# Cross-attention in units of two tiles, with the order of scores, products and projections changed

## The edit

A unit is now two tiles. TensorE projects tile r wholly (24 matmuls), turns the keys of tile r-1, makes the first scores of tile r-2, adds the products of tiles r-4 and r-3 in one stretch, makes the second scores of r-2, turns the keys of r, and projects tile r+1 in two halves with the two rounds of scores of r-1 behind them. Turned keys go into bank 0 for odd tiles and bank 1 for even ones. Four probability buffers replace two (two lie in memory that later holds weights), four value buffers replace two, and the split keys have two buffers each. ScalarE and VectorE follow the new order; the loops and their first and last steps are rewritten.

```diff
@@ buffers
-        kt_hi = sb("kt_hi", [P, NG, P], f32r, attn)
-        kt_lo = sb("kt_lo", [P, NG, P], f32r, attn)
-        v_sb = [sb(f"v_sb{i}", [P, C], f32, attn) for i in range(2)]
-        probs = [sb(f"probs{i}", [P, HG, 2, TOK], f32, attn) for i in range(2)]
+        kt_hi = [sb(f"kt_hi{i}", [P, NG, P], f32r, attn) for i in range(2)]
+        kt_lo = [sb(f"kt_lo{i}", [P, NG, P], f32r, attn) for i in range(2)]
+        v_sb = [sb(f"v_sb{i}", [P, C], f32, attn) for i in range(4)]
+        probs = [early_probs, [sb(f"odd_probs{i}", [P, HG, 2, TOK], f32, attn) for i in range(2)]]
+        def turned_in(r):
+            return kv_ps[:, 1 - r % 2]
@@ ScalarE
             def sigmoid(it, r, half):
                 act.wait_ge(s_made, n_of(it, r, 2, half + 1))
-                act.wait_ge(av_made, n_of(it, r, 2, half + 1))
-                s.activation(probs[half][:], s_ps[:], ACT.Sigmoid).then_inc(probs_made, 1)
+                wait(act, av_made, n_of(it, r, 2, half - 1))
+                s.activation(probs[r % 2][half][:], s_ps[:], ACT.Sigmoid).then_inc(probs_made, 1)
-            def step(it, r, keys=True):
-                if not (is_first(it, r, 0) or is_first(it, r, 1)):
-                    sigmoid(it, r - 2, 1)
-                if keys:
-                    square(it, r)
-                if not is_first(it, r, 0):
-                    sigmoid(it, r - 1, 0)
+            def two_tiles(it, r):
+                square(it, r)
+                for half in range(2):
+                    sigmoid(it, r - 2, half)
+                square(it, r + 1)
+                for half in range(2):
+                    sigmoid(it, r - 1, half)
@@ VectorE
-            def step(it, r, keys=True, more=True):
-                copy_values(it, r - 1)
-                split_turned(it, r - 1)
-                if more:
-                    high_part(it, r + 1)
-                if keys:
-                    sum_squares(it, r)
-                    normalise(it, r)
+            def two_tiles(it, r):
+                normalise(it, r - 1)
+                high_part(it, r + 1)
+                sum_squares(it, r)
+                split_turned(it, r - 1)
+                normalise(it, r)
+                copy_values(it, r)
+                split_turned(it, r)
+                high_part(it, r + 2)
+                sum_squares(it, r + 1)
+                copy_values(it, r + 1)
@@ TensorE
-            def turn_keys(it, r):
+            def turn_keys(it, r, last=False):
                 pe.wait_ge(k_normed, n_of(it, r, 1, 1))
-                pe.wait_ge(v_copied, n_of(it, r, 1, 1))
+                if r % 2:
+                    pe.wait_ge(k_kept, n_of(it, r, 1, 1 if last else 2))
+                else:
+                    pe.wait_ge(v_copied, n_of(it, r, 1, 1))
-            def step(it, r, project_it=True):
-                if project_it:
-                    projection(it, r, 0, 6)
-                turn_keys(it, r - 1)
-                if project_it:
-                    projection(it, r, 6, 12)
-                if not too_early(it, r - 2):
-                    attend(it, r - 2, 0)
-                    attend(it, r - 2, 1)
-                scores(it, r - 1, 0)
-                if project_it:
-                    projection(it, r, 12, 24)
-                scores(it, r - 1, 1)
+            def two_tiles(it, r, attended=True):
+                projection(it, r, 0, 24)
+                turn_keys(it, r - 1)
+                scores(it, r - 2, 0)
+                for tile in (r - 4, r - 3) if attended else ():
+                    for half in range(2):
+                        attend(it, tile, half)
+                scores(it, r - 2, 1)
+                turn_keys(it, r)
+                projection(it, r + 1, 0, 12)
+                scores(it, r - 1, 0)
+                projection(it, r + 1, 12, 24)
+                scores(it, r - 1, 1)
```

More of the change, by code:

```diff
@@ L133, in perceiver_block @@
         setup.close()
+        first_slots = ExitStack()
+        early_probs = [sb(f"even_probs{i}", [P, HG, 2, TOK], f32, first_slots) for i in range(2)]
+        first_slots.close()
         w_hi, w_lo = [], []
@@ L179, in perceiver_block @@
         k_n = sb("k_n", [P, H, D], f32, attn)
-        kt_hi = sb("kt_hi", [P, NG, P], f32r, attn)
-        kt_lo = sb("kt_lo", [P, NG, P], f32r, attn)
-        v_sb = [sb(f"v_sb{i}", [P, C], f32, attn) for i in range(2)]
-        probs = [sb(f"probs{i}", [P, HG, 2, TOK], f32, attn) for i in range(2)]
-        zeros = probs[-1][:, 0].rearrange("p j t -> p (j t)")
+        kt_hi = [sb(f"kt_hi{i}", [P, NG, P], f32r, attn) for i in range(2)]
+        kt_lo = [sb(f"kt_lo{i}", [P, NG, P], f32r, attn) for i in range(2)]
+        v_sb = [sb(f"v_sb{i}", [P, C], f32, attn) for i in range(4)]
+        probs = [early_probs, [sb(f"odd_probs{i}", [P, HG, 2, TOK], f32, attn) for i in range(2)]]
+        zeros = probs[1][1][:, 0].rearrange("p j t -> p (j t)")
         psum_a = ExitStack()
@@ L441, in _ @@
             step(0, 1)
-            with pool.Fori(0, nq) as it:
-                for r in range(2, 6):
+            step(0, 2)
+            step(0, 3)
+            with pool.Fori(0, nq - 1) as it:
+                for r in range(4, 8):
                     step(it, r)
-            step(nq, 2)
-            step(nq, 3, last=True)
+            for r in range(4, 8):
+                step(nq - 1, r, last=(r == 7))
             pool.wait_ge(once("xn_made"), TT)
@@ L493, in square @@
                     .then_inc(k_kept, 1)
-            def step(it, r, keys=True):
-                if not (is_first(it, r, 0) or is_first(it, r, 1)):
-                    sigmoid(it, r - 2, 1)
-                if keys:
-                    square(it, r)
-                if not is_first(it, r, 0):
-                    sigmoid(it, r - 1, 0)
-            step(0, 0)
-            step(0, 1)
-            with act.Fori(0, nq) as it:
[L506 to L511, removed]
+            def two_tiles(it, r):
[5 more added lines that the diff above has]
+                    sigmoid(it, r - 1, half)
+            square(0, 0)
+            square(0, 1)
+            two_tiles(0, 2)
+            with act.Fori(0, nq) as it:
+                two_tiles(it, 4)
+                two_tiles(it, 6)
+            for half in range(2):
+                sigmoid(nq, 2, half)
+            for half in range(2):
+                sigmoid(nq, 3, half)
             act.wait_ge(av_made, 2 * (NKT + 1))
@@ L666, in high_part @@
             def high_part(it, r):
+                if isinstance(it, int) and 4 * it + r >= NKT:
+                    return
                 if isinstance(it, int):
@@ L677, in split_turned @@
                 dve.wait_ge(t_made, n_of(it, r, 1, 1))
-                wait(dve, s_made, n_of(it, r, 2))
-                turned = kv_ps[:, 1].rearrange("p (g k) -> p g k", g=NG)
-                v.tensor_copy(kt_hi[:], turned).then_inc(kt_hi_made, 1)
+                wait(dve, s_made, n_of(it, r, 2, -2))
+                turned = turned_in(r).rearrange("p (g k) -> p g k", g=NG)
+                hi, lo = kt_hi[r % 2][:], kt_lo[r % 2][:]
+                v.tensor_copy(hi, turned).then_inc(kt_hi_made, 1)
                 dve.wait_ge(kt_hi_made, n_of(it, r, 1, 1))
-                v.tensor_tensor(kt_lo[:], turned, kt_hi[:].bitcast(f32), ALU.subtract).then_inc(kt_lo_made, 1)
+                v.tensor_tensor(lo, turned, hi.bitcast(f32), ALU.subtract).then_inc(kt_lo_made, 1)
             def copy_values(it, r):
                 dve.wait_ge(v_made, n_of(it, r, 1, 1))
-                wait(dve, av_made, n_of(it, r, 2))
-                v.tensor_copy(v_sb[r % 2][:], kv_ps[:, 1]).then_inc(v_copied, 1)
+                wait(dve, av_made, n_of(it, r, 2, -4))
+                v.tensor_copy(v_sb[r % 4][:], kv_ps[:, 1]).then_inc(v_copied, 1)
             def sum_squares(it, r):
@@ L753, in _ @@
             normalise(0, 0)
[L756 to L762, removed]
+            copy_values(0, 0)
+            split_turned(0, 0)
+            high_part(0, 2)
+            sum_squares(0, 1)
+            copy_values(0, 1)
+            two_tiles(0, 2)
+            with dve.Fori(0, nq - 1) as it:
+                two_tiles(it, 4)
+                two_tiles(it, 6)
+            two_tiles(nq - 1, 4)
+            two_tiles(nq - 1, 6)
+            normalise(nq, 3)
+            split_turned(nq, 3)
             dve.wait_ge(av_made, 2 * (NKT + 1))
@@ L1051, in projection @@
                         wait(pe, k_kept, n_of(it, r))
+                        if r % 2:
+                            wait(pe, kt_lo_made, n_of(it, r, 1, -1))
                     if m == 12:
                         wait(pe, v_copied, n_of(it, r))
-                        wait(pe, kt_lo_made, n_of(it, r))
+                        if r % 2:
+                            wait(pe, kt_lo_made, n_of(it, r))
                     project(it, r, m // 12, m % 12 // 3, m % 3)
-            def turn_keys(it, r):
+            def turn_keys(it, r, last=False):
```

(54 more changed lines are left out.)

## What the kernel has to compute

```python
# x: 256 x 512, context: 25088 x 512, 16 heads of 32 columns
qh = heads(layernorm(x) @ Wq.T); kh = heads(context @ Wk.T); vh = heads(context @ Wv.T)
qh = layernorm(qh, gq, bq) * scale
kh = layernorm(kh, gk, bk)                       # over the 32 columns of each head
attn = sigmoid(einsum('bhqd,bhkd->bhqk', qh, kh))
x = x + einsum('bhqk,bhkd->bhqd', attn, vh) @ Wp.T + bp
x = x + linear_attention(layernorm(x))           # untouched
x = x + experts(layernorm(x))                    # untouched
```

## The kernel as it stood

| | |
|---|---|
| time, median of 3 runs | 3021.32 us (3021.06 to 3024.84) |
| the profiled execution's own time | 3023.51 us |
| its span | 3021.8 us |
| TensorE busy over the span | 98% |
| VectorE, ScalarE, GpSimd busy | 47%, 49%, 29% |
| TensorE busy from 1000 to 1600 us | 600.00 of 600.00 us |
| granted TensorE clock there | 1.00 |

### Its profile

One profiled execution on the slowest core, in us unless ns is written; L12 is line 12 of the kernel. 1 busy time (PEld: TensorE's weight loads), 2 busy tenths in 40 slices (PEclk: granted clock), 3 DMA queues, 4 the chain that ended last, 5 costly groups with the idle time before them and its releaser, 6 DMA issues.

```text
span 3021.8 us, 69076 instructions
## 1 busy us (share of the span) xinstructions
PE 2954.1 (98%) x28514; PEld 2327.0 (77%) x28514; DVE 1409.8 (47%) x1962; ACT 1474.4 (49%) x1450; POOL 873.7 (29%) x615
## 2 busy tenths in 40 slices
PE   6999999999999999999999999986999999999999
PEld 4777777777777777777777777753999998999998
DVE  5333333333333333333333333336658856657754
ACT  1444444444444444444444444440646555646554
POOL 3444444444444444444444444430000000000000
PEclk8999999999999999999999999997999999999999
DMA  5000000000000000000000010001455555555553
GB/s 202 28 24 28 24 28 24 28 24 28 24 28 24 28 24 28 24 28 24 28 24 28 24 28 24 28 1 56 154 181 182 183 194 195 195 183 190 178 188 133
DMA packets 53359, 231.64 MB, mean 77 GB/s; under 512 B 6056, under 2 KB 6312, under 8 KB 31920
## 3 DMA queue, kind: packets, MB, share of 16 engines
q1 hardware_dynamic: 53296, 230.74, 22.5%
HBM read 230.19 MB, written 0.52 MB: 76 GB/s over the span
## 4 chain that ended last, share of the span: by engine, by line
PE 95%; DVE 3%; issue 1%; ACT 1%; DMA 0%; POOL 0%; POOLq 0%; SPq 0%; DVEq 0%; ACTq 0%
PE kv_ps L1041 38%; PE f_ps L1288 22%; PE o_ps L1087 12%; PE s_ps L1075 12%; PE y_ps L1272 5%; PE kv_ps L1062 3%; PE pm L1155 1%; DVE w_lo L632 1%; DVE pre L909 0%; ACT w_hi L522 0%; PE pm L1203 0%; DMA wk_rows<-wk_dram 0%; PE kv_ps L1034 0%; PE pm L1144 0%; DVE lin_norm L809 0%
## 5 line engine op out<-in xcount | busy, mean ns | idle before, releaser
L483 ACT ACTIVATE probs<-s_ps 128x2048 f32<-128x2048 f32 x392 | 737.7, 1882 | 718.6 <-PE s_ps L1075 718.5
L429 POOL TENSOR_TENSOR k_var<-k_var,neg_half 128x16 f32<-128x16 f32 x196 | 571.0, 2913 | 15.5 <-POOL k_var L425 0.2
L419 POOL TENSOR_TENSOR ctx_lo<-ctx_raw,ctx_hi 128x512 fp32r<-128x512 f32 x196 | 251.8, 1285 | 1117.9 <-DVE ctx_hi L673 1117.9
L698 DVE TENSOR_TENSOR k_n<-k_centred,k_var 128x496 f32<-128x496 f32 x196 | 134.4, 686 | 711.4 <-POOL k_var L429 711.4
L632 DVE TENSOR_TENSOR w_lo<-w_raw,w_hi 128x2048 fp32r<-128x2048 f32 x160 | 366.4, 2291 | 175.4 <-ACT w_hi L522 175.3
L1288 PE MATMUL f_ps<-h_hi,w_hi 128*128 128x256 f32 x1536 | 428.8, 279 | 0.0
L1288 PE MATMUL f_ps<-h_lo,w_hi 128*128 128x256 f32 x1536 | 427.8, 279 | 0.0
L1288 PE MATMUL f_ps<-h_hi,w_lo 128*128 128x256 f32 x1536 | 427.8, 279 | 0.0
L1087 PE MATMUL o_ps<-probs,v_sb 128*32 128x256 f32 x6272 | 380.8, 383 | 0.2 <-ACT probs L483 0.2
L1041 PE MATMUL kv_ps<-wk_hi,ctx_hi 128*128 128x512 f32 x784 | 347.3, 443 | 4.3 <-DVE q_lo L751 2.8
L522 ACT ACTIVATE w_hi<-w_raw 128x2048 fp32r<-128x2048 f32 x160 | 305.9, 1913 | 70.2 <-PE y_ps L1272 62.4
(11 more groups left out here) (194 smaller groups left out, 4850.7 us busy)
## 6 DMA issues: line engine op xcount, KB each, us to landing
w_raw<-w_dram SPq DMA_DIRECT2D x160, 1024.0 KB, 4.8
ctx_raw<-ctx_dram SPq DMA_DIRECT2D x196, 256.0 KB, 2.6
qkv_w<-qkv_w_dram SPq DMA_DIRECT2D x1, 3072.0 KB, 13.1
bias_rows<-bias_rows_dram SPq DMA_DIRECT2D x1, 1280.0 KB, 16.6
wq<-wq_dram SPq DMA_DIRECT2D x1, 1024.0 KB, 5.5
wk_rows<-wk_dram SPq DMA_DIRECT2D x1, 1024.0 KB, 7.5
wv<-wv_dram SPq DMA_DIRECT2D x1, 1024.0 KB, 9.7
out_w<-out_w_dram SPq DMA_DIRECT2D x1, 1024.0 KB, 17.7
```

What stands on the lines that cost most here:

```text
L419: g.tensor_tensor(ctx_lo[r % 2][:], raw[r % 4][:], ctx_hi[r % 2][:].bitcast(f32), ALU.subtract).then_inc(ctx_lo_made, 1)
L429: g.tensor_tensor(k_var[:, 2], k_var[:, 1], neg_half[:].to_broadcast([P, H]), ALU.pow)\
L483: s.activation(probs[half][:], s_ps[:], ACT.Sigmoid).then_inc(probs_made, 1)
L698: v.tensor_tensor(k_n[:, :, 0:D - 1], k_c[:, :, 0:D - 1], per_row(k_var[:, 2], D - 1), ALU.mult)\
```

## Expected

TensorE never idles in the attention, so only time between unlike runs could be gained and only a new wait could lose. 0.25 us per pair, 98 pairs: 3021 - 24 + 5 = 3002 us, 8 in 10 between 2986 and 3018.

## Measured

The kernel now needs 1.4% less time.

| | before | after |
|---|---|---|
| median of 4 runs each | 3023.03 us (3021.06 to 3024.84) | 2980.37 us (2978.66 to 2986.89) |
| ratio of the runs | | 0.9863, 95% interval 0.9846 to 0.988 |
| span of the profiled execution | 3021.8 us | 2985.2 us |
| pair of tiles in the attention | 20.15 us | 19.69 us |
| start of the copy that ends the attention | 2026.98 us | 1987.58 us |

The kernel is 42.7 us faster; the forecast was 19. In the profiled executions the attention ends 39.4 us earlier. The part behind it, which the change does not touch, took 994.8 us before (3021.8 - 2026.98) and 997.6 us after.

The account below looks back on a forecast made before the run.

Parts of the forecast that it names:

- no new wait: Sigmoids and key chain in the attention: all were said to fit, about 0.5 us to spare for the tightest two.
- start and end: First and last steps of the attention: score rounds with only a 1.88 us sigmoid between, transposes awaiting keys; 5 us lost.
- The strongest way to slower: A late sigmoid holds a score round by some 0.5 us per pair, 49 us, ending near 3050 us; slower 0.13.
- the sum per pair: TensorE border time saved per two tiles in the attention: 0.25 us, over 98 pairs 24 us.
- 1.88 of border time before, 1.63 after: Estimated TensorE border time in us per two tiles; the 1.63 was estimated from the nearest borders.
- A border at the products 0.1 us: Last projection matmul before the products: 0.33 us between starts against 0.23 to 0.24, so 0.10 us extra.
- the price of the score round: A score round with its two borders inside the projection: about 0.4 us more than its six steps of 0.115 us.
- one step length: Projection matmuls on TensorE: 0.23 to 0.24 us from one start to the next.
- The new direct borders: Places after the change where scores meet transposes or products directly, estimated from the nearest borders within the 1.63 us.
- 14 borders with 10: Borders per two tiles: 14 before (four score rounds, two runs of products, two of transposes), 10 after.

## Looking back

### Why the prediction was right in kind and too small by half

The forecast was 3002 us (2986 to 3018), 19 us faster; the kernel took 2980.37 us, 42.7 us faster.

**The main cause of the 42.7 us.** From 100 to 1950 us TensorE has no idle time in either trace, at a granted clock of 1.00 in both, and it loses time where a run of matmuls of one kind gives way to another. Per pair of tiles the change takes 0.55 us from the projection and 0.14 us from the products and adds 0.23 us to the transposes; 0.46 us over 98 pairs are 45 us, of which the start and the end of the attention give about 5 back. With one half of a score round moved into the middle of the long projection run, and no wait or matmul added, the kernel took 3028.45 us beside 3028.55 us for the kernel before: three steps moved, the whole gain gone.

**Not the new buffers or room for the other engines.** With all buffers and the unit of two tiles kept and the long runs broken up, the kernel was slower than the one before (ratio 1.0094). A wait of 0.17 us per pair is in that; the other 0.54 us above the changed kernel's pair is borders, more than the 0.46 us that the change had gained. Moving a score round, which spaces the sigmoids otherwise, left the attention's end where it was, within 0.2 us.

**What was right.** Borders, priced by distances between starts, were the mechanism, no new wait bound in the steady state, and start and end gave back about 5 us: TensorE's waits there went from 7.2 to 11.9 us in sum. The strongest way to slower, a late sigmoid, did not come: TensorE has no wait from 400 to 1600 us. A wait that does bind if the order is a little different was not seen at all: the copy of a tile's values needs the products of four tiles earlier. With the transposes put between the two tiles' products it cost 1.05 us per pair and the kernel took 3117.09 us.

**The step that failed: the size of the sum per pair.** It was put at 0.25 us (1.88 of border time before, 1.63 after) and measured 0.46. Two terms were short, and a third was nearly right.

- "A border at the products 0.1 us": this counted only the late start of the products; the slow first step of the scores behind them was in the price of the score round. What the products themselves lose at their ends was left out: in the traces the last of their eight groups of four takes 0.11 us longer when scores follow, and the first 0.02 us longer than those behind it. Run by run they take 1.865 us, but 1.751 us if products follow and 1.840 us at the end of the stretch: 0.14 us per pair that the sum did not have. The rows of the kernel before could not show this, since every run of products there ended at scores; 1.86 us was taken as pure work.
- The projection was priced at one step length throughout. In the second half of the run of 24 a step takes 0.227 us instead of 0.2315 us: 12 steps, 0.05 us. The values' half between a run of keys and transposes takes 2.725 us, between two score rounds 2.967 us.
- The new direct borders, scores with transposes and with products, had no row to go by and were taken from the nearest ones. That came out nearly right: without the two terms above, the traces give 0.50 us saved on the projection less 0.23 us on the transposes, 0.27 us where the forecast had 0.25. How the 1.63 us was added up is not on record, so the 0.02 us cannot be put down to one border. Transposes did become dearer, 0.527 us when scores follow and 0.414 us between scores and projection, against 0.356 us inside a projection.

**Kinds of border.** The prediction compared 14 borders with 10. The number is not what decides: with the transposes put back inside the projection there is one run more and the pair of tiles still takes 19.69 us (ratio 0.9862, against 0.9863 for the change), while half a score round put into the same projection, two runs more, cost 0.43 us per pair. Transposes and projection use the same array shape (128 by 128 in the rows), scores and products others (32 by 128 and 128 by 32). The Trainium skill, in TensorEngine Tiling (Array Packing), section Key Properties under Tiling Modes, states that changing the tiling mode, and not merely the tile, drains TensorE. The traces fit this in part: each visit to a score round costs 0.09 us ahead of it, 0.11 us in its first step, 0.10 us in its last and 0.10 us in the first projection step behind it, about 0.4 us beyond its steps. The page gives no price for it. But a border without a change of shape is not free either: behind transposes the first projection step takes 0.32 us, 0.08 more than the next. So the shape is not the whole of it, and that a drain is what takes this time was not shown by a run of its own.

### What to carry to other kernels

On an engine that never idles, price the order of its work by the distances between starts of runs, and each kind of border from its own row, with the shape on both sides; a run's length between two borders is not its work, so look for one that is followed by its like. Then list, for each new place, which earlier run frees the buffer that the next engine needs: here the second half of the products hides a copy that costs 1.05 us per pair if it is uncovered. A matmul's modelled end hides part of a short wait, and short gaps are not printed as idle time (here 0.17 us per pair was on no list), so compare run lengths between kernels before saying that nothing waits.

### What the runs showed of the hardware that was not expected

- A projection step takes about 0.2315 us behind a border and 0.227 us later in the run. In the changed kernel the quicker steps begin with the distance from the 11th matmul to the 12th, for keys as for values. With the transposes inside the projection they begin with the 7th step of the keys that follow the other transposes, with half a score round ahead also with the 7th, and with the 6th in the values behind products. Behind every border the slower steps come back. What sets their beginning stays open.
- A semaphore wait whose condition is met cost nothing visible here: between keys and values of the long run TensorE waits for the copied values, and the step there is 0.227 us. With the score round moved, the long run has waits for the context's low part and for the kept keys in its middle, and the step there is 0.227 us too. So the borders' price is not that of the waits in the program.
- The untouched part behind the attention took 994.8, 997.6, 999.2, 994.9, 1000.7, 998.3 and 994.8 us in the seven profiled executions (span less the start of the copy that ends the attention), without a visible relation to the edits. The profiled spans of the two kernels differ by 36.6 us where the medians differ by 42.7; 2.8 us of that gap is this part, and the rest stands in no trace. The attention is steadier: in two kernels with borders of the same kinds it ended at 1987.58 and 1987.40 us.
